# Two attention hops: one-hots from loaded head rows, scores spread through 12 bf16 rows, tail scores added on VectorE

## The diff under test

Before the hops, the nodes of the heads are stored as rows of bf16 in DRAM. In the hops SyncE loads the 512 heads of a group, spread to all 128 partitions, at least three groups ahead, and VectorE makes the turned one-hot (compare with the partition's number) and the mask (two operations in one instruction) straight from them; the turning by TensorE and both copies by ScalarE go. The tail scores are added to the head scores by VectorE (`x_sum`), no longer by an f32 matmul with the identity. VectorE splits each score into three bf16 parts; TensorE turns the 12 columns in one transpose, ScalarE copies the 12 rows out of PSUM, and four bf16 matmuls with constant selectors `pick_k` spread them, in place of four f32 transposes. The running maximum of a node is put into the same instruction as the group's maximum, and totals are rescaled and added in one instruction. The pipeline has five stages instead of four. The gathers and their waits are the same.

```diff
-            only_lo = sbr("only_lo", [P, T1])
+            lo_rows = sbr("lo_rows", [P, CHUNKS, P], BF16)
...
-                sp.wait_ge(kept_rdy, CHUNKS // 2)
+                sp.wait_ge(kept_rdy, CHUNKS // 2 + 1)
+                sp.dma_start(lo_d.rearrange("g (k e) -> (g k) e", k=KT).rearrange("(c t) e -> t c e", t=P), lo_rows[:]
+                             ).then_inc(list_st, 16)
...
+                for k in range(KT):
+                    link(dve.tensor_copy(pick_k[:, k, :], ident_f[0:SP_ROWS, k:k + 1].broadcast_to([SP_ROWS, P])))
+                for j in range(1, 3):
+                    for k in range(KT):
+                        c = j * KT + k
+                        link(dve.tensor_tensor(pick_k[:, k, :], pick_k[:, k, :],
+                                               ident_f[0:SP_ROWS, c:c + 1].broadcast_to([SP_ROWS, P]), ALU.add))
...
+                act.wait_ge(kept_rdy, CHUNKS // 2)
+                act.activation(lo_rows[:], by_tile[:, :, 0, :], ACT.Copy).then_inc(kept_rdy, 1)
...
+                        def head_rows(g, u):
+                            wait_tick(sp, tick, lo_in, g * 16)
+                            wait(sp, lower_rdy, g - 7)
+                            sp.dma_start(lo_wide[:, u % 8, :], lo_d[ds(g, 1), :].broadcast_to([P, GE])).then_inc(lo_in, 16)
+
+                        def round_of(it, last=False):
+                            for u in range(8):
+                                if not last or u + LO_AHEAD < 8:
+                                    head_rows(it * 8 + u + LO_AHEAD, u + LO_AHEAD)
+                                if not last and u % 4 == 3:
+                                    half(it + 1, u // 4)
...
+                        for g in range(LO_AHEAD):
+                            head_rows(g, g)
+                        round_of(0)
+                        with loop(sp, 1, rounds - 1) as it:
+                            round_of(it)
+                        round_of(rounds - 1, last=True)
...
+                        def turn_scores(g, p):
+                            wait(pe, score_rdy, g + 1)
+                            wait(pe, s_kept, g)
+                            pe.transpose(ps_turn[0:SP_ROWS, 0:P], s_parts[:, p].rearrange("p j k -> p (j k)"), ident_b[:]
+                                         ).then_inc(s_turned, 1)
+
                         def spread(g, p):
-                            wait(pe, score_rdy, g + 1)
+                            wait(pe, s_kept, g + 1)
                             wait(pe, masked_rdy, g - 1)
                             for k in range(KT):
-                                mm = pe.transpose(ps_s[:, p, k * P:(k + 1) * P],
-                                                  score[:, p, k:k + 1].broadcast_to([P, P]), ident_f[:])
+                                mm = pe.matmul(ps_s[:, p, k * P:(k + 1) * P], lhsT=pick_k[:, k, :], rhs=s_rows[:, p, :],
+                                               start=True, stop=True)
                             mm.then_inc(s_spread, 1)
 
                         def turn_prob(g, p):
@@ -1134,27 +1166,18 @@
                                                   ident_f[:])
                             mm.then_inc(p_turned, 1)
 
-                        def turn_hot(g, p):
-                            wait(pe, hot_rdy, g + 1)
-                            wait(pe, lower_rdy, g)
-                            for k in range(KT):
-                                mm = pe.transpose(ps_hot[:, k * P:(k + 1) * P], hot[:, p, k, :], ident_b[:])
-                            mm.then_inc(hot_turned, 1)
-
                         def scores(g, p, u, bb):
-                            wait(pe, landed[u], (g - u) * 8 + 64)
                             wait(pe, hot_t_rdy, g + 1)
                             wait(pe, score_rdy, g - 1)
                             for k in range(KT):
                                 for j in range(3):
-                                    pe.matmul(ps_x[:, p, k * R:(k + 1) * R], lhsT=hot_t[:, p, k * P:(k + 1) * P],
+                                    mm = pe.matmul(ps_x[:, p, k * R:(k + 1) * R], lhsT=hot_t[:, p, k * P:(k + 1) * P],
                                               rhs=a_split[:, ds(bb, 1), j, :].rearrange("p a r -> p (a r)"),
-                                              start=(k == 0 and j == 0), stop=False, skip_group_check=True)
-                            mm = pe.matmul(ps_x[:, p, 0:KT * R], lhsT=ident_f[:], rhs=rows[:, u, :, SC:SC + R],
-                                           start=False, stop=True, skip_group_check=True)
+                                              start=(j == 0), stop=(j == 2))
                             mm.then_inc(x_rdy, 1)
 
                         def sums(g, p, u):
+                            wait(pe, landed[u], (g - u) * 8 + 64)
                             wait(pe, prob_rdy, g + 1)
                             wait(pe, added, g - 1)
                             for k in range(KT):
@@ -1163,44 +1186,40 @@
                             mm.then_inc(summed, 1)
 
                         def body(i, u, stages, block_of):
-                            _, a, b, c = stages
+                            _, a, b, _, c = stages
+                            if b:
+                                turn_scores(i - 2, u % 2)
+                            if c:
+                                turn_prob(i - 4, u % 2)
                             if a:
-                                turn_hot(i - 1, (u - 1) % 2)
+                                scores(i - 1, (u - 1) % 2, (u - 1) % 8, block_of(1))
                             if b:
                                 spread(i - 2, u % 2)
                             if c:
-                                turn_prob(i - 3, (u - 3) % 2)
-                            if a:
-                                scores(i - 1, (u - 1) % 2, (u - 1) % 8, block_of(1))
-                            if c:
-                                sums(i - 3, (u - 3) % 2, (u - 3) % 8)
+                                sums(i - 4, u % 2, (u - 4) % 8)
                         pipelined(pe, live(pe) * UNROLL, body, group_block, NB - 1)
 
                     @block.scalar
                     def _(act):
                         def body(i, u, stages, _):
-                            _, a, b, c = stages
-                            p = (u - 1) % 2
-                            if a:
-                                g = i - 1
-                                wait(act, hot_turned, g + 1)
-                                wait(act, x_rdy, g - 1)
-                                act.activation(hot_t[:, p, :], ps_hot[:, 0:GE], ACT.Copy).then_inc(hot_t_rdy, 1)
-                                wait(act, masked_rdy, g - 1)
-                                act.activation(lower[:, p, :], ps_hot[:, 0:GE], ACT.Copy, bias=-BIG, scale=BIG
-                                               ).then_inc(lower_rdy, 1)
+                            _, _, s, b, c = stages
+                            if s:
+                                g, q = i - 2, u % 2
+                                wait(act, s_turned, g + 1)
+                                wait(act, s_spread, g - 1)
+                                act.activation(s_rows[:, q, :], ps_turn[0:SP_ROWS, 0:P], ACT.Copy).then_inc(s_kept, 1)
                             if c:
-                                g = i - 3
+                                g, q = i - 4, u % 2
                                 wait(act, p_turned, g + 1)
                                 wait(act, summed, g - 1)
-                                act.activation(prob[:, p, :], ps_p[:], ACT.Copy).then_inc(prob_rdy, 1)
+                                act.activation(prob[:, q, :], ps_p[:], ACT.Copy).then_inc(prob_rdy, 1)
                             if b:
-                                g, q = i - 2, 1 - p
+                                g, q = i - 3, (u - 3) % 2
                                 wait(act, masked_rdy, g + 1)
                                 wait(act, p_turned, g - 1)
                                 act.activation(prob_t[:, q, :], masked[:, q, :], ACT.Exp, bias=m_neg[:, q:q + 1])
                                 wait(act, added, g - 1)
-                                act.activation(alpha[:, q, :], m_diff[:, q, :], ACT.Exp).then_inc(exp_rdy, 1)
+                                act.activation(alpha[:, q:q + 1], m_diff[:, q:q + 1], ACT.Exp).then_inc(exp_rdy, 1)
                         pipelined(act, live(act) * UNROLL, body)
 
                     @block.vector
@@ -1209,64 +1228,60 @@
 
                         def body(i, u, stages, block_of):
 
-                            z, a, b, c = stages
+                            z, a, _, b, c = stages
                             if b:
-                                g, p = i - 2, u % 2
-                                bb = block_of(2)
+                                g, p = i - 3, (u - 3) % 2
+                                m_of = m_run[:, ds(block_of(3), 1)]
```

(150 more changed lines are left out.)

8 lines of the change are left out of this document (1 added, 7 removed).

## What the kernel has to compute

```python
# 6250 nodes x 64 channels, 200000 edges (src = head, dst = tail), 50 edge types
def hop(emb):                                   # twice, each followed by emb /= norm(emb)
    a_input = jnp.concatenate([emb[head], emb[tail]], axis=-1)
    h = a_input @ fc_w.T + fc_b
    e = jnp.sum(h * relation_emb[edge_type], axis=-1)
    e = jnp.where(e > 0, e, 0.2 * e)
    m = jax.ops.segment_max(e, head, num_segments=N)
    ex = jnp.exp(e - m[head])
    w = ex / jax.ops.segment_sum(ex, head, num_segments=N)[head]
    return jax.ops.segment_sum(emb[tail] * w[:, None], head, num_segments=N) + emb
x = layernorm(x + two_hops(x))
weight = gru_cell(h, h, w_ih, w_hh, b_ih, b_hh) # h: a 64 x 64 matrix, flattened
x = layernorm(x + relu(segment_sum((x @ weight)[row] * norm, col)))   # graph convolution
```

## Baseline

| | |
|---|---|
| time, median of 3 runs (lowest, highest) | 8023.26 us (8022.59, 8024.96) |
| the profiled execution, its time and its span | 8041.23 us, 8039.4 us |
| busy: TensorE, weight load | 5703.6 us (71%), 3904.1 us (49%) |
| busy: VectorE, ScalarE, GpSimd | 4758.3 us (59%), 2378.4 us (30%), 5792.7 us (72%) |
| indirect gathers of the two hops | 3264, four in each of 816 groups |

### Its profile

One profiled execution on the slowest core, in us unless ns is written; L12 is line 12 of the kernel. 1 busy time (PEld: TensorE's weight loads), 2 busy tenths in 40 slices (PEclk: granted clock), 3 DMA queues, 4 the chain that ended last, 5 costly groups with the idle time before them and its releaser, 6 DMA issues. The chain is left out here.

```text
span 8039.4 us, 180791 instructions
## 1 busy us (share of the span) xinstructions
PE 5703.6 (71%) x46173; PEld 3904.1 (49%) x46175; DVE 4758.3 (59%) x24755; ACT 2378.4 (30%) x4713; POOL 5792.7 (72%) x5647
## 2 busy tenths in 40 slices
PE   0991699999001477777877767777778778588885
PEld 0110111111001377777777766777677677466664
DVE  6888655555001466666666666666666666555555
ACT  2000000000000244444444444454444444122221
POOL 0888877777777577777777747777777777277775
PEclk9995899999555688788788877888887887588987
DMA  2992588887001211222222222122212122233332
GB/s 68 306 308 65 147 245 244 244 244 214 4 4 21 62 53 53 53 53 53 53 53 53 53 48 53 53 53 53 53 53 53 53 53 53 33 69 69 69 68 55
DMA packets 375222, 721.44 MB, mean 90 GB/s; under 512 B 210771, under 2 KB 259946, under 8 KB 325886
## 3 DMA queue, kind: packets, MB, share of 16 engines
q10 hardware_dynamic: 76307, 411.51, 15.9%
q0 software_dynamic: 180560, 257.90, 15.0%
q1 hardware_dynamic: 118298, 51.38, 2.9%
HBM read 693.09 MB, written 19.44 MB: 89 GB/s over the span
## 5 line engine op out<-in xcount | busy, mean ns | idle before, releaser
L1108 POOL DMA_INDIRECT rows<-tab_d,stage_idx x3264 | 3090.4, 947 | 1103.8 <-issue 968.9
L214 POOL DMA_INDIRECT rec_d<-stage_rec,stage_row x1600 | 1956.7, 1223 | 673.3 <-issue 662.9
L424 PE MATMUL ps_gate<-ring,h_sb 128*1 128x512 f32 x3072 | 1488.0, 593 | 0.2 <-issue 0.2
L1150 PE MATMUL ps_x<-a_split,hot_t 128*128 x9792 | 578.4, 198 | 781.1 <-DMA rows<-tab_d,stage_idx 778.8
L1252 DVE SCALAR_TENSOR_TENSOR picked<-iota_f,typ_e,ps_x 128x50 f32<-128x50 f32 x3264 | 679.7, 264 | 685.3 <-PE ps_x L1153 681.4
L1161 PEld LDWEIGHTS ps_g<-rows,prob 128*128 128x128 f32 x6528 | 1073.0, 236 | 10.6 <-ACT prob L1196 9.3
L1161 PE MATMUL ps_g<-rows,prob 128*128 128x65 f32 x6528 | 1024.6, 311 | 2.8 <-ACT prob L1196 2.8
L1452 POOL DMA_INDIRECT y_rows<-y_d,stage_src x768 | 734.6, 957 | 369.6 <-issue 217.1
L1150 PEld LDWEIGHTS ps_x<-a_split,hot_t 128*128 128x128 bf16 x9792 | 463.8, 104 | 1013.3 <-issue 966.2
L1220 DVE CUSTOM_DVE_ANT_0 masked<-lower,ps_s 128x512 f32<-128x512 bf16 x816 | 561.8, 689 | 549.2 <-ACT lower L1190 409.2
L1188 ACT ACTIVATE hot_t<-ps_hot 128x512 bf16<-128x512 bf16 x816 | 487.2, 597 | 1272.0 <-PE ps_hot L1141 1227.6
(11 more groups left out here) (289 smaller groups left out, 7814.6 us busy)
## 6 DMA issues: line engine op xcount, KB each, us to landing
ring<-w_ih ACTq DMA_DIRECT2D x192, 1024.0 KB
ring<-w_hh ACTq DMA_DIRECT2D x192, 1024.0 KB
rows<-tab_d,stage_idx POOLq DMA_INDIRECT x3264
rec_e<-list_lo_d SPq DMA_DIRECT2D x216, 128.0 KB
rec_d<-stage_rec,stage_row POOLq DMA_INDIRECT x1600
y_rows<-y_d,stage_src POOLq DMA_INDIRECT x768
rec_d<-blank ACTq DMA_DIRECT2D x1, 3584.0 KB, 32.5
rec_e<-rec_d SPq DMA_DIRECT2D x1, 3584.0 KB, 11.0
```

Source lines behind the costliest of these rows:

```text
L214: pool.indirect_dma_start(out=rec_d, out_offset=bass.IndirectOffsetOnAxis(ap=stage_row[:, h, j:j + 1], axis=0), in_=stage_rec[:, h, j, :], ...
L424: mm = pe.matmul(ps_gate[:, s, :], lhsT=h_sb[:, kc:kc + 1], rhs=ring[:, pc % RING, q, :], start=(kc == 0), stop=(kc == KC - 1))
L1108: pool.indirect_dma_start(out=rows[:, h * 4 + g, k, :], out_offset=None, in_=tab_d[hop], in_offset=bass.IndirectOffsetOnAxis(ap=stage_idx[ ...
L1150: pe.matmul(ps_x[:, p, k * R:(k + 1) * R], lhsT=hot_t[:, p, k * P:(k + 1) * P], rhs=a_split[:, ds(bb, 1), j, :].rearrange("p a r -> p (a r)"),
```

## Measured

Run time stayed within half a per cent, up by 0.39%.

The kernel after takes 8055.86 us (median of 8 runs, 8053.34 to 8058.75) against 8024.35 us (8 runs, 8022.17 to 8028.74) on the same chip: a ratio of 1.0039, 95% interval 1.0028 to 1.0050, or 31.5 us more. The forecast was 8027 us, within 0.2%, with a range up to 8050 us.

The account below looks back on a forecast made before the run. GpSimd's gathers were taken to bound the hops at an unchanged 4.97 us per group, with nothing removed on the path; some 3 us of fixed costs on the 8023 us it started from gave 8027 us, range 8014 to 8050 us.

Parts of the forecast that it names:

- GpSimd sets the pace of the hops: In the two hops, GpSimd's four gathers per group and their gaps take 4.97 us, and it hardly ever waits for other engines.
- VectorE's longer chain fits in the group: In the hops, VectorE's work per group goes from 3.26 to 4.42 us, below GpSimd's 4.97 us.
- The feared group of 5.27 us: In the hops, dependent VectorE operations make a group 5.27 us instead of 4.97, about 8268 us in all; slower: chance 0.19.
- The gathers left "as they are": In the hops, the change leaves the gathers, their number and size alone, at 947 ns of work each; nothing removed lies on the path.
- The fixed costs before the hops and in their drains: A ScalarE copy and a store before the hops and one more stage in each hop's drain: some 3 us together.

## Afterwards

### Why the prediction was wrong: the gather has no fixed price

**The main cause.** VectorE's two bf16 compares over 512 columns hold up those of GpSimd's gathers that begin 75 to 225 ns after the start of a compare. Before the change one gather took 946.8 ns in the mean, after it 951.5, and over the 3264 gathers of the hops that is 15.4 of the 29.5 us between the two profiled executions; about 9.5 us of it lie in gathers that begin during a compare, and the rest is told further down. All 115 gathers over 1000 ns in the kernel after begin during one of the compares. With the same one-hot and mask made without these compares (a two-input operation with a constant in PSUM, and a copy on ScalarE), no gather was over 1000 ns, and the kernel took 8031.08 us, 1.0011 of the kernel before instead of 1.0039 and inside the range of the forecast, although VectorE had more work. With two such compares added to the kernel before, and nothing else, it took 8034.36 us instead of 8022.94.

In "SBUF — State Buffer", "Who interferes with whom", the Trainium skill says that VectorE's `tensor_scalar` can enter a mode that uses the port pair shared with GpSimd, and that the one that comes second is blocked until the first is done. The traces agree on who blocks whom, and that the delay is the shorter the later in the compare a gather begins; the longest delay in the kernel after, 1086 - 947 = 139 ns, and in the kernel before with two compares added, 1141 - 944 = 197 ns, are shorter than the 348 ns that the compare's row shows.

**GpSimd sets the pace of the hops: right.** The profile after has it waiting 3.4 us in all for TensorE's sums, and 991.3 us in gaps that nothing else ends, against 25.6 and 968.9 before: the sum of the two is the same.

**VectorE's longer chain fits in the group: right.** The forecast added up 4.42 us per group; the profile shows 75.58 us of work in a stretch of some 20 groups, 3.8 us. The estimate was high because several of the small operations overlap in the rows. The feared group of 5.27 us did not come (5.02 us), and TensorE's 1.2 GHz (granted clock 0.50) in the hops did not lengthen the streams either: with that clock, but without the wide compares, the streams of gathers took 2038.9 us each, against 2051.2 and 2049.2 (4.9 us of that per hop is the median gather of 944 instead of 947 ns in that profile).

**The gathers left "as they are", and so nothing lost: this step failed.** The forecast kept a gather at 947 ns because number and size of the gathers stay, and asked of the new compares only whether VectorE had time for them, as if VectorE and GpSimd did not meet. The gathers took 951.5 ns in the mean instead, and up to 1086. The narrow compares of the hops before (275 ns, 128 columns) gave little warning: 4 gathers were over 1000 ns, the longest 1031. But the page of the kernel before had one elsewhere. The gathers of the convolution, beside bf16 compares over 256 to 512 columns, took 957 ns in the mean:

```profile
L1452 POOL DMA_INDIRECT y_rows<-y_d,stage_src x768 | 734.6, 957 | 369.6 <-issue 217.1
```

All 74 of them over 1000 ns begin while one of those compares runs.

**The fixed costs before the hops and in their drains, forecast at 3 us together, were too small: 9.6 us.** The trace shows 3.1 us before the first gather; the wait for the stored list of tiles got 4.0 us shorter when the head rows were stored behind it. The drains of the two hops grew by 6.5 us. Part of that stands in the second drain in lines like these, of TensorE and VectorE in the kernel after, where an engine waits for nothing that the profile shows:

```profile
6905.21 0.28 PE L1174 MATMUL ps_x<-a_split,hot_t 128*128 x3 [4.75 <-issue]
...
6910.13 0.16 DVE L1276 TENSOR_TENSOR s_parts<-s_rest,s_parts 128x4 bf16<-128x4 f32 x1 [2.60 <-issue]
...
8036.87 1.76 DVE L1339 TENSOR_TENSOR x<-acc,var 128x1536 f32<-128x1536 f32 x1 [2.45 <-issue]
```

The last of them, in the layer norm at the end, makes most of the 3.4 us there. In the kernel without the wide compares the drains took 22.8 and 24.6 us (46.0 together before, 52.5 after) and the end 62.5 us (61.8 before, 65.2 after), so these pauses are not a price of the five stages alone. The trace has a transfer of a queue of kind `instruction` inside each of the three (16 KB at 6902.8 us, 8 KB at 6908.1 and at 8035.1 us), so the engines may have been waiting for their code; no run tests that.

**The rest of the longer gathers.** Of the 15.4 us, about 9.5 us lie in the gathers that begin during a compare (556 x (967.0 - 946.2) = 11.6 us, against 570 x (949.8 - 946.2) = 2.1 us for the narrow compares before, where 946.2 ns is the mean of the others). The other 6 us lie in gathers outside the compares, which are at most 45 ns longer than the median. 284 of these are over 955 ns, and 273 of the 284 begin while VectorE picks the scores, as here:

```profile
4602.64 0.27 DVE L1264 SCALAR_TENSOR_TENSOR picked<-iota_f,typ_e,x_sum 128x50 f32<-128x50 f32 x1
4602.75 0.97 POOL L1134 DMA_INDIRECT rows<-tab_d,stage_idx  x1 [0.30 <-issue]
```

In all, 659 gathers begin there and outside the compares, with a mean of 955.8 ns: 659 x (955.8 - 946.2) = 6.3 us. Before the change the same instruction read the scores from PSUM, and of the 344 gathers that began during it 3 were over 955 ns; now it reads `x_sum`, which the change put into SBUF. The kernel without the wide compares keeps `x_sum` and has 150 such gathers of 631; the kernel before with two compares added reads PSUM and has none of 426. So the tail scores added on VectorE seem to have a price of their own.

**What stays open.** No run changes `x_sum` alone, so its 6 us are read from where the gathers begin and not shown by an experiment. The pauses in the drains and at the end are not explained for certain.

### What to carry to other kernels

Where GpSimd's indirect DMAs set the pace, a VectorE operation is not free because VectorE has idle time: ask whether it can run while a gather begins, and put wide bf16 compares from and to SBUF in another form (here with a second input in PSUM) or on ScalarE. Look at the min, median and max of the pacing instruction, not only at its mean, and at what the same instruction takes in other stages: a median that stays while the longest grow says that something collides with it. Before an engine's load is cut, make sure that the engine is on the path; here TensorE gave up transposes and matmuls and ScalarE two copies per group, and GpSimd's gathers went on setting the pace.

### What the runs showed of the hardware

A gather that begins during a 512-column bf16 compare took up to 1086 ns (1141 ns in the kernel before with two compares added) instead of 944 to 947 ns, and in the kernel after only those that began 75 to 225 ns after the compare's start took over 955 ns. The compares are held up too: the mask's took 348 ns in the median and 575 ns at most, and all 200 compares that began 500 to 650 ns after the start of a gather took over 400 ns. A gather that begins during an f32 operation over 50 columns with both inputs in SBUF took up to 992 ns in the kernel after; with one of the two in PSUM, up to 957 ns in the kernel before. The same one-hot made by an operation whose second input lies in PSUM took 745 ns, and none of the 543 gathers that began during it took over 947 ns. An operation that takes twice as long was the cheaper one for the kernel.
